# Smaller first transfers, a turned second layer in the last step, and mixing by output chunk

### Which function is being tuned?

```python
# x: (2, 1024, 256) f32; two stages, each with a residual
x = x + moe(x, cond)
x = x + mix(x, cond)

def moe(x, cond):        # E = 4 experts, H = 1024, top 2 for each batch entry
    w_be = ...           # router: segment means of x, cond -> softmax -> top 2 weights
    mask = ones(E, L); mask[1, 341:682] = 0; mask[2, :341] = 0
    out = 0
    for e in range(E):
        h = gelu(x @ ew1[e] + eb1[e])
        out += w_be[:, e] * mask[e] * (h @ ew2[e] + eb2[e])
    return out + gelu(x @ sw1 + sb1) @ sw2 + sb2

def mix(x, cond):
    w = weight * cond[:, None, :] / 16              # (b, 256, 256)
    w = w * rsqrt(sum(w * w, axis=2) + 1e-8)
    E = x.reshape(b, 256, 1024)                     # four consecutive tokens make one row
    return einsum('boi,bil->bol', w, E).reshape(b, 1024, 256)
```

### Which lines change?

In the beginning the 512 KB of the first group's tokens come as two transfers of 256 KB, and the first weights as 128 KB, 128 KB and 256 KB pieces; DVE does both parts of the first weight chunk (POOL did one), and the first chunk's matmuls are put in another order.

In the last step the second layer has the tokens on the output's partitions: pieces of `h` are the stationary operand (128x128), the weights the moving one (128x256), so that a chunk has twelve matmuls of 256 columns in place of six of 512. The expert's weight and mask can then no longer be applied per column at the end, and are applied to `h` instead: ACT writes `h_hi` scaled, in three segments, and DVE `h_lo` from gelu, coefficient and `h_hi`. The sums of the earlier steps are transposed at the start of the last step, copied to `last_sums`, and added by DVE when the second layer is done. The last group's two halves (`r`) get through the second layer one after the other at the end, and each is then mixed by output chunk. For this four banks are needed for the rows, so that `hid` has two banks instead of four in the last step, and `conv(2)` comes after the last `first`.

```diff
 assert -(-HEAD // R) == D - WRIST // R
 
 
-PARTS = [(0, 0, RH, 6), (0, RH, RH, 7), (1, 0, RH, 10), (1, RH, 1, T_LAST), (1, RH + 1, 1, T_LAST)]
+
+PARTS = [(0, 0, RH, 6), (0, RH, RH, 7), (1, 0, RH, 10)]
+
+
+LAST = [(r, oc) for r in range(RH) for oc in range(DC)]
+LAST_BY_SP, LAST_BY_ACT = LAST[:-1], LAST[-1]
 
 H_RING, HID_RING, G_RING = 4, 4, 3
-WARM_UPS = 10
+WARM_UPS = 7
 LAG = 3
 
...
-            return {0: mlp[1], 1: mlp[0], 2: mlp[0], 3: mlp[0], 4: hid[2:]}[k][ic]
+            return {0: mlp[1], 1: mlp[0], 2: mlp[0]}[k][ic]
 
         def t_all(k, ic):
             return t_bank(k, ic)[:, 0:PARTS[k][2] * D]
 
-        def conv_bank(k, oc):
-            return {3: hid[oc], 4: mlp[1][oc]}[k] if k > 2 else t_bank(k, oc)
+
+        def last_rows(r, ic):
+            return (mlp[1] if r == 0 else hid[2:])[ic][:, 0:D]
+
+        def last_conv(r, oc):
+            return (hid if r == 0 else mlp[0])[oc][:, 0:D]
+
+
...
         @block.sync
         def _(sp):
-            sp.dma_start(acc[:, 0], xt[:, 0]).then_inc(x_landed[0], 16)
-            sp.dma_start(w1_raw[:, 2:4], w1s[:, 2:4]).then_inc(sw1_landed[1], 16)
+            for c in range(DC):
+                sp.dma_start(acc[:, 0, c], xt[:, 0, c]).then_inc(x0_landed[c], 16)
+            for k in (1, 2):
+                a, z = W1_CHUNKS[k]
+                sp.dma_start(w1_raw[:, a:z], w1s[:, a:z]).then_inc(sw1_landed[k], 16)
             sp.dma_start(sm[:], small).then_inc(small_landed, 16)
-            sp.dma_start(w1_raw[:, 4:6], w1s[:, 4:6]).then_inc(sw1_landed[2], 16)
             sp.dma_start(w2_raw[:, 0:2], w2s[:, 0:2]).then_inc(sw2_landed[0], 16)
-            sp.dma_start(w1_raw[:, 6:8], w1s[:, 6:8]).then_inc(sw1_landed[3], 16)
+            for k in (3, 4):
+                a, z = W1_CHUNKS[k]
+                sp.dma_start(w1_raw[:, a:z], w1s[:, a:z]).then_inc(sw1_landed[k], 16)
             sp.dma_start(w2_raw[:, 2:8], w2s[:, 2:8]).then_inc(sw2_landed[1], 16)
             for g in range(1, GROUPS):
                 sp.dma_start(acc[:, g], xt[:, g]).then_inc(x_landed[g], 16)
@@ -274,7 +307,11 @@
                     sp.wait_ge(y_ready, DC * k + oc + 1)
                     sp.dma_start(out[b, oc, :, r * D:(r + rs) * D],
                                  acc[:, 2 * b + r // RH, oc, in_rows(r, rs)]).then_inc(stored, 16)
-            sp.wait_ge(stored, 16 * DC * len(PARTS))
+            for m, (r, oc) in enumerate(LAST_BY_SP):
+                sp.wait_ge(y_ready, DC * len(PARTS) + m + 1)
+                sp.dma_start(out[B - 1, oc, :, (RH + r) * D:(RH + r + 1) * D],
+                             acc[:, GROUPS - 1, oc, last_cols(r)]).then_inc(stored, 16)
+            sp.wait_ge(stored, 16 * DC * (len(PARTS) + RH))
...
-
-            a, z = W1_CHUNKS[0]
-            pool.wait_ge(sw1_hi_ready[0], 1)
-            g.tensor_tensor(w1_lo[:, 0, a:z], w1_raw[:, a:z], w1_hi[:, 0, a:z], ALU.subtract).then_inc(sw1_ready[0], 1)
...
-            act.dma_start(w1_raw[:, 0:2], w1s[:, 0:2]).then_inc(sw1_landed[0], 16)
+            act.dma_start(w1_raw[:, 0:1], w1s[:, 0:1]).then_inc(sw1_landed[0], 16)
...
             def high_x(grp):
-                act.wait_ge(x_landed[grp], 16)
+                if grp > 0:
+                    act.wait_ge(x_landed[grp], 16)
                 for c in range(DC):
+                    if grp == 0:
+                        act.wait_ge(x0_landed[c], 16)
                     nc.scalar.activation(x_hi[:, grp, c], acc[:, grp, c], ACT.Copy).then_inc(x_hi_ready[grp], 1)
 
             def high_w1(k):
                 a, z = W1_CHUNKS[k]
-                act.wait_ge(sw1_landed[a // 2], 16)
+                act.wait_ge(sw1_landed[k], 16)
                 nc.scalar.activation(w1_hi[:, 0, a:z], w1_raw[:, a:z], ACT.Copy).then_inc(sw1_hi_ready[k], 1)
...
+            def keep_last_sums(_):
+                for r in range(RH):
+                    for c in range(IC):
+                        act.wait_ge(last_turned, IC * r + c + 1)
+                        nc.scalar.activation(last_sums[:, r, c], last_rows(r, c), ACT.Copy).then_inc(last_sums_ready, 1)
+
+            def scale_high(n):
+                act.wait_ge(gelu_ready, n + 1)
+                act.wait_ge(h_used, n - H_RING + 1)
+                for s, _, _, i0, i1 in pieces(1):
+                    k = (SLOTS - 1) * SEG + s
+                    last = nc.scalar.activation(of_block(h_hi[:, n % H_RING], i0, i1), of_block(gelu[:, n % G_RING], i0, i1),
+                                                ACT.Copy, scale=coef[:, B - 1, k:k + 1])
+                last.then_inc(h_scaled, 1)
+
             high_x(0)
-            high_w1(1)
             high_w1(2)
 
             after = {(0, 0): [(high_w1, 3), (high_w2, 0)], (0, 1): [(high_w1, 4)], (0, 2): [(high_w2, 1)],
                      (0, 3): [(high_w2, 2)], (0, 4): [(high_x, 1)], (0, 5): [(high_w2, 3)],
                      (1, 0): [(high_x, 2)], (1, 3): [(high_x, 3)],
-                     (8, 5): [(copy_rows, 0)], (9, 5): [(copy_rows, 1)], (11, 5): [(copy_rows, 2)]}
+                     (8, 5): [(copy_rows, 0)], (9, 5): [(copy_rows, 1)], (11, 1): [(keep_last_sums, 0)], (11, 5): [(copy_rows, 2)]}
...
-                    nc.scalar.activation(gelu[:, n % G_RING], hid[n % HID_RING][:], ACT.Gelu_apprx_tanh,
+                    nc.scalar.activation(gelu[:, n % G_RING], hid_bank(n)[:], ACT.Gelu_apprx_tanh,
                                          bias=by).then_inc(gelu_ready, 1)
+                    if t == T_LAST:
+                        scale_high(n)
...
-            copy_rows(3)
-            copy_rows(4)
+            for r in range(RH):
+                for c in range(IC):
+                    act.wait_ge(last_rows_added, IC * r + c + 1)
+                    nc.scalar.activation(rows_hi[:, c, last_cols(r)], rows[:, c, last_cols(r)], ACT.Copy).then_inc(last_hi_ready, 1)
+            act.wait_ge(y_ready, DC * (len(PARTS) + RH))
+            r, oc = LAST_BY_ACT
+            act.dma_start(out[B - 1, oc, :, (RH + r) * D:(RH + r + 1) * D],
+                          acc[:, GROUPS - 1, oc, last_cols(r)]).then_inc(stored, 16)
...
             def low_x(grp):
                 for c in range(DC):
-                    dve.wait_ge(x_hi_ready[grp], c + 1)
-                    v.tensor_tensor(x_lo[:, grp, c], acc[:, grp, c], x_hi[:, grp, c], ALU.subtract).then_inc(x_lo_ready[grp], 1)
+                    low_x_chunk(grp, c)
+
+            def high_w1(k):
+                a, z = W1_CHUNKS[k]
+                dve.wait_ge(sw1_landed[k], 16)
+                v.tensor_copy(w1_hi[:, 0, a:z], w1_raw[:, a:z]).then_inc(sw1_hi_ready[k], 1)
 
             def low_weights(n, j):
                 u = n % 2
@@ -602,12 +671,23 @@
                 else:
                     v.tensor_tensor(w2_lo[:, u, q], w2_raw[:, q], w2_hi[:, u, q], ALU.subtract).then_inc(w2_ready, 1)
 
+
+            def scale_low(n):
+                dve.wait_ge(h_scaled, n - HC * T_LAST + 1)
+                for s, _, _, i0, i1 in pieces(1):
+                    k = (SLOTS - 1) * SEG + s
+                    last = v.scalar_tensor_tensor(out=of_block(h_lo[:, n % H_RING], i0, i1),
+                                                  in0=of_block(gelu[:, n % G_RING], i0, i1), scalar=coef[:, B - 1, k:k + 1],
+                                                  in1=of_block(h_hi[:, n % H_RING], i0, i1), op0=ALU.mult, op1=ALU.subtract)
+                last.then_inc(h_ready, 1)
+
             v.memset(run_sum[:], 0.0).then_inc(dve_step, 1)
             chain[0] += 1
-            a, z = W1_CHUNKS[0]
-            dve.wait_ge(sw1_landed[0], 16)
-            v.tensor_copy(w1_hi[:, 0, a:z], w1_raw[:, a:z]).then_inc(sw1_hi_ready[0], 1)
-            low_x(0)
+            high_w1(0)
+            low_w1(0)
+            low_x_chunk(0, 0)
+            high_w1(1)
+            low_x_chunk(0, 1)
             low_w1(1)
             low_w1(2)
...
-                    if n >= H_RING:
-                        dve.wait_ge(h_used, n - H_RING + 1)
-                    dve.wait_ge(gelu_ready, n + 1)
-                    v.tensor_copy(h_hi[:, n % H_RING], gelu[:, n % G_RING]).then_inc(h_hi_ready, 1)
-                    dve.wait_ge(h_hi_ready, n + 1)
-                    v.tensor_tensor(h_lo[:, n % H_RING], gelu[:, n % G_RING], h_hi[:, n % H_RING],
-                                    ALU.subtract).then_inc(h_ready, 1)
+                    if t == T_LAST:
+                        scale_low(n)
+                    else:
+                        if n >= H_RING:
+                            dve.wait_ge(h_used, n - H_RING + 1)
+                        dve.wait_ge(gelu_ready, n + 1)
+                        v.tensor_copy(h_hi[:, n % H_RING], gelu[:, n % G_RING]).then_inc(h_hi_ready, 1)
+                        dve.wait_ge(h_hi_ready, n + 1)
+                        v.tensor_tensor(h_lo[:, n % H_RING], gelu[:, n % G_RING], h_hi[:, n % H_RING],
+                                        ALU.subtract).then_inc(h_ready, 1)
...
-            add_step(T_LAST, 0)
```

(163 more changed lines are left out.)

3 lines of the change are left out of this document (removed).

### What does the profiler show before the change?

The page is one execution under the profiler, slowest core; times in us unless marked ns, Lnnn a source line. Parts: engine busy times, 40 slices in busy tenths (PEclk is TensorE's granted clock), DMA queues, the critical chain, the costliest instruction groups (busy, mean ns, idle before and its releaser), DMA issues.

```text
span 276.3 us, 3758 instructions
## 1 busy us (share of the span) xinstructions
PE 270.2 (98%) x1282; PEld 228.4 (83%) x1282; DVE 181.5 (66%) x373; ACT 110.5 (40%) x198; POOL 23.0 (8%) x64
## 2 busy tenths in 40 slices
PE   7999999999999999999999999999999999999984
PEld 6788888788788888888888888889999888888764
DVE  2895879463698489866468566469887664455364
ACT  4754232221565654444444412256536122123203
POOL 3400000248600000000100000000000000000000
PEclk9999999999999999999999999999999999999999
DMA  6930000004303402140001230000020010000022
GB/s 197 395 135 2 0 1 2 0 1 155 154 12 140 155 0 89 69 155 0 2 2 45 113 152 2 2 4 2 2 78 2 20 58 2 2 4 0 2 76 76
DMA packets 5214, 15.96 MB, mean 58 GB/s; under 512 B 1216, under 2 KB 1728, under 8 KB 4160
## 3 DMA queue, kind: packets, MB, share of 16 engines
q1 hardware_dynamic: 5040, 15.26, 15.2%
q10 hardware_dynamic: 144, 0.26, 0.3%
HBM read 13.42 MB, written 2.10 MB: 56 GB/s over the span
## 4 chain that ended last, share of the span: by engine, by line
PE 95%; DMA 2%; DVE 1%; ACT 0%; issue 0%; DVEq 0%
PE mlp L656 16%; PE mlp L658 16%; PE mlp L657 16%; PE hid L762 15%; PE hid L756 15%; PE hid L759 15%; DMA acc<-in_xt_dram 2%; PE mlp L694 1%; DVE x_lo L594 0%; DVE acc L577 0%; PE hid L656 0%; ACT x_hi L385 0%; DVE acc L552 0%; PE hid L658 0%; PE hid L657 0%
## 5 line engine op out<-in xcount | busy, mean ns | idle before, releaser
L631 DVE CAST h_hi<-gelu 128x512 fp32r<-128x512 f32 x96 | 40.9, 426 | 77.8 <-ACT gelu L456 77.5
L456 ACT ACTIVATE gelu<-hid,b 128x512 f32<-128x512 f32 x64 | 44.0, 689 | 99.5 <-PE hid L762 99.5
L756 PE MATMUL hid<-x_hi,w_hi 128*128 128x512 f32 (+1 forms) x192 | 73.2, 381 | 0.0
L759 PE MATMUL hid<-x_hi,w_lo 128*128 128x512 f32 (+1 forms) x192 | 72.8, 379 | 0.1
L762 PE MATMUL hid<-x_lo,w_hi 128*128 128x512 f32 (+1 forms) x192 | 72.7, 379 | 0.1
L658 PE MATMUL mlp<-h_hi,w_lo 128*128 128x512 f32 (+1 forms) x192 | 72.6, 378 | 0.0
L657 PE MATMUL mlp<-h_lo,w_hi 128*128 128x512 f32 (+1 forms) x192 | 72.6, 378 | 0.0
L656 PE MATMUL mlp<-h_hi,w_hi 128*128 128x512 f32 (+1 forms) x192 | 72.5, 378 | 0.0
L633 DVE TENSOR_TENSOR h_lo<-gelu,h_hi 128x512 fp32r<-128x512 f32 x96 | 67.1, 699 | 3.3
L762 PEld LDWEIGHTS hid<-x_lo,w_hi 128*128 128x128 f32 x192 | 36.0, 188 | 6.7 <-DVE x_lo L594 0.4
L759 PEld LDWEIGHTS hid<-x_hi,w_lo 128*128 128x128 f32 x192 | 36.1, 188 | 6.6 <-POOL w_lo L307 0.4
(11 more groups left out here) (116 smaller groups left out, 136.3 us busy)
## 6 DMA issues: line engine op xcount, KB each, us to landing
w_raw<-in_w1e_dram SPq DMA_DIRECT2D x4, 1024.0 KB, 4.8
w_raw<-in_w2e_dram SPq DMA_DIRECT2D x4, 1024.0 KB, 5.1
acc<-in_xt_dram SPq DMA_DIRECT2D x4, 512.0 KB, 10.3
out_dram<-acc SPq DMA_DIRECT2D x6, 256.0 KB, 2.1
w_raw<-in_w1s_dram SPq DMA_DIRECT2D x3, 256.0 KB, 7.3
w_raw<-in_w2s_dram SPq DMA_DIRECT2D x1, 768.0 KB, 9.1
out_dram<-acc SPq DMA_DIRECT2D x4, 128.0 KB, 1.9
w_raw<-in_w1s_dram ACTq DMA_DIRECT2D x1, 256.0 KB, 4.5
```

Of the source, the lines that this page charges most:

```text
L456: nc.scalar.activation(gelu[:, n % G_RING], hid[n % HID_RING][:], ACT.Gelu_apprx_tanh, bias=by).then_inc(gelu_ready, 1)
L631: v.tensor_copy(h_hi[:, n % H_RING], gelu[:, n % G_RING]).then_inc(h_hi_ready, 1)
L756: nc.tensor.matmul(to, w1_hi[:, w, j, c], m_hi, start=(c == 0), stop=False)
L759: nc.tensor.matmul(to, w1_lo[:, w, j, c], m_hi, start=False, stop=False)
```

### How fast was the old version?

| | before |
|---|---|
| time, median of 3 (range) | 278.26 us (278.01 to 278.31) |
| the profiled execution: its time, its span | 278.53 us, 276.3 us |
| granted TensorE clock, mean | 0.998 |
| PE busy | 270.2 us (98%) |
| DVE, ACT, POOL busy | 181.5, 110.5, 23.0 us |
| PE's share of the chain that ended last | 95% |
| ACT gelu 128x512, one | 689 ns |
| ACT bias add on 128x170, mean of its group | 392 ns |
| ACT copy of 128x512 out of PSUM | 594 to 598 ns |
| DVE multiply and add on 128x170 out of PSUM, mean of its group | 343 ns |
| DVE cast, subtract on 128x512 (one chunk's split) | 426 + 699 ns |

### What was predicted before the run?

PE was taken to bound the kernel, with gains only at its two ends: 278.3 us less 1.5 at the end and 0.9 at the start gives 275.9 us, 8 in 10 between 274.8 and 277.7.

### Faster or slower?

Run time went down by 0.51%.

The changed kernel took 276.72 us in the median of four executions (276.30 to 277.21), against 278.16 us before (278.01 to 278.31): a ratio of 0.9949, 95% interval 0.9935 to 0.9962, or 1.4 us less. The executions of the changed kernel spread over 0.9 us, those of the kernel before over 0.3 us.

The account below looks back on a forecast made before the run.

Parts of the forecast that it names:

- That PE bounds the kernel and only its two ends can gain: Whole kernel: PE is busy for 98% of the span, so gains come only at the ends, where PE waits for others.
- The tail: Last second-layer to last mixing matmul: 5.8 us shrink to 24 matmuls at 0.119 us, 2.9 us, a gain of 2.9 us.
- The price inside the last step: PE in the last step: eight transposes cost 0.8 to 1.2 us more and the 256-column matmuls 0.4 us.
- The eight transposes: Last step on PE: at most 0.1 to 0.15 us each, 0.8 to 1.2 us that used to lie in the tail.
- The halved matmuls: Last step on PE: 96 matmuls of 256 columns at 0.119 us instead of half of 0.23 us, costing 0.4 us.
- the end, predicted 1.5 us: End of the kernel: the shorter tail less the added PE work in the last step, net gain about 1.5 us.
- The start, predicted 0.9 us "in full": Second hidden chunk begins about 0.9 us sooner than 8.06 us; PE has work from there on, so all counts.
- The way to the other side: Last eight chunks: longer chain, two hidden banks, PE waits about 0.5 us each, ending at 279.5 us; chance of slower 0.11.
- The 1.9 us estimated for ACT: Last step, each chunk: scaled copies about 1.2 us beside the 0.69 us gelu, against 2.7 us of matmuls; ACT keeps up.

### Why was the prediction right in its direction and 0.8 us too hopeful?

Predicted were 275.9 us, between 274.8 and 277.7; measured were 276.72 us against 278.16 before, and 276.54 against 278.09 when both were taken again.

The sure part of the gain is the end of the kernel. With the new last step and the old start it took 277.30 us against 278.09, 0.8 us less, and its slowest execution (277.47 us) was faster than the fastest before (278.00). The other 0.6 to 0.8 us come from the new start, but only beside the new end: together they took 276.54 to 276.72 us in the median, while the new start alone took 278.10 us, no change. What the start adds also varies with the execution, from nothing to 1.2 us (277.43 to 276.08 us against 277.30). Predicted was a gain of 2.4 us, 1.5 from the end and 0.9 from the start. By the times the end fell short of that by 0.7 us, the start by 0.1 to 0.3 us.

**That PE bounds the kernel and only its two ends can gain: right.** Between the start and the last step the gelus keep one distance to those of the kernel before, within 0.02 us, in all of steps 4 to 10, for the new start alone, the new end alone and three executions with both; whatever was won by step 1 arrived at the last step in full. Inside the first step it is not so: in one execution of the changed kernel the third chunk began 1.17 us sooner than before (8.30 against 9.47), but PE had to wait once more, at 12.5 us, for the low part of later weights, and 0.89 us were left.

**The tail, predicted 2.9 us shorter: measured 2.5.** From the last second-layer to the last mixing matmul passed 5.77 us, after the change 3.25. The mechanism held: weighted add and transposes are gone from it, and the first half's mixing covers the second half's add and split. What was mis-sized is the rest: the sum took 24 matmuls without a gap, but the second half's split ends 0.3 us after the first half's mixing (270.49 to 270.93 instead of one distance of 0.12). Of the 2.5 us the stagger of the halves carries 1.0: with both halves taken through the last chunks together the time rose from 276.3 to 277.3 us and the tail to 4.23 us. The other 1.5 us come with the turned second layer, whose sums need neither the weighted add (1.0 us) nor a transpose behind it. This split was measured for the stagger and follows by subtraction for the rest. The mixing by output chunk is a side matter: with the old order put back the kernel took 276.43 us instead of 276.31, and 0.04 us of that stand in the traces behind the last matmul.

**The price inside the last step, predicted 1.2 to 1.6 us: measured 1.7.** The eight transposes cost 0.90 us, as the sum had it (0.8 to 1.2). The halved matmuls cost more than the 0.4 us of the sum. 48 of them start between 263.44 and 269.06 us, 0.1196 us apart, so a pair takes 0.2392 us; in the kernel before a 512-column matmul takes 0.2267 us (31 starts from 237.78 to 244.58 us). That is 0.0125 us more for each of the step's 48 pairs, 0.6 us. The error was in reading 0.23 us as the distance of the wide ones; at two digits the rounding was as large as the term. The rest of the step took another 0.2 us that no row assigns. The Trainium skill, "TensorE: Matmul & The Clock Gate", section "Back-to-back issue gap", gives for an isolated matmul a part that grows with the columns and a fixed 2.5 ns, and a fixed part is what makes narrow matmuls dearer. The trace agrees on the form but not on the size: the line through 226.7 and 119.6 ns for 512 and 256 columns leaves 0.418 ns for a column and 12.5 ns fixed, in this stream where each matmul has its own weight load.

**So the end, predicted 1.5 us: 1.05 us by the traces, 0.8 us by the time** of the end alone. These 1.05 us include 0.23 us behind the last mixing matmul (3.32 us to 3.09), a stretch that the sum left as it was. In the profile of the end alone the start happened to be 0.21 us later, which is most of the difference between the two figures.

**The start, predicted 0.9 us "in full": this is the step that failed.** The second hidden chunk did begin 0.9 us sooner, at 7.17 us against 8.06, and the two subtractions that held it took 0.68 us each, with nothing on POOL beside them, instead of 1.79 us together. (The parts of the new start were only run together, so what each of them is worth is not shown.) That PE has work from there on did not hold: the third chunk's weights, one of the transfers that now stand behind a split one, landed near 8.1 us in one profiled execution (PE waited 0.79 us, and the steps behind were 0.15 us later than before the change) and by 6.2 us in another of the same kernel (no wait, 0.89 us earlier than before). The prediction followed the chain only to the next chunk and took the landings as fixed. With that one transfer issued about 0.9 us earlier and from ACT's queue it landed at 5.6 us, and the five times drew together, 276.07 to 276.39 us, where the ten of the changed kernel lie between 276.08 and 277.43. The two profiles and this cure show that the late landing cost the profiled execution its gain; that it is also the cause in the other executions near 277 us is likely, but they have no profile. The Trainium skill, "DMA: Bandwidth & Descriptors", section "Queues, rings and completion order", says that each DMA engine takes turns between the queues that have work, packet by packet. The run on ACT's queue is in keeping with it: the second half of the tokens, on the other queue, landed at 5.36 us instead of 4.61.

A second thing moves the start, and the prediction left it out: the clock of TensorE, which in these traces rises to its full level only at some point of the first 8 us. With the third chunk's weights issued early in both, one execution had full clock from 4.8 us and one, the slowest of eight, only from 7.6 us. In the later one the second chunk began at 7.78 us instead of 7.13, with the other engines level within 0.13 us, and all of steps 1 to 8 were 0.55 us later. In the two profiles of the changed kernel full clock came at 6.4 and at 6.9 us and the second chunk began at 6.91 and at 7.17 us. The third chunk of the later one had to wait for its weights in any case.

Why the same order of transfers ends at 6.2 us once and at 8.1 us another time was not settled, nor why the new start alone, 0.35 us shorter by the median of its spans (275.95 against 276.3), shows no gain in its times.

**The way to the other side, PE waiting half a microsecond in each of the last chunks for the longer chain on ACT: did not come.** ACT took 0.7 us for the gelu and 1.1 us for three scaled copies in each chunk, 1.8 us against 2.7 us of matmuls, and two hidden banks were enough: PE has no such wait in the profile. The 1.9 us estimated for ACT was right. The price put on this way was too low by its own terms: 275.9 us and eight waits of half a microsecond make 279.9 us, not 279.5.

### What carries over to other kernels?

When a kernel is bound by one engine from its first transfer to its last store, look at the two ends, and follow each of them over several chunks: what makes the first chunk early shifts the wait to the transfer behind it. Here one early issue of that transfer was worth 0.2 to 0.4 us in the median, and none of nine executions with it (either order of mixing) was over 276.5 us. A start that no longer waits for data is also open to the clock: the matmuls that used to be hidden behind a wait then stand in the path. At the end, finish the last tile in two parts one after the other, so that the first part's matmuls cover the second part's work on the other engines (1.0 us here). Run the parts of a change alone and together: here 0.8 us and nothing made 1.4 to 1.55 us. Narrow matmuls are paid for: take their distance with three digits, from the starts of a long row of them.

### What was not expected of the hardware?

- In the changed kernel the first chunk's matmuls start 0.43 us apart (5.22, 5.65, 6.07, 6.50), which is 512 columns at 1.2 GHz, and from 6.9 us on 0.23 us apart, near the 2.4 GHz level, although PE had done 14 warm-up matmuls from 1.52 us on. The profile shows a granted clock of 1.00 in all of these stretches, but only because the trace has no record of the clock so early: its first one, of full clock, begins at 6.93 us. In the other profiles with the same 14 warm-ups it begins at 4.83, 5.56, 6.39, 7.16 and 7.57 us, with the 20 warm-ups of the old start at 5.50 and 7.12 us, and in each the starts are at the closer distance from there on. The earliest and the latest, 2.7 us apart, belong to the same start, and about half a microsecond is lost between them. With the old start the later rise cost nothing that shows: the third chunk began 0.21 us later, and the tokens had landed 0.22 us later.
- One and the same program had one transfer of 256 KB land 4.1 us after its issue in one execution and 6.0 us in another (6.2 and 8.1 us in the span).
- The time exceeds the span by 1.8 us in most executions, but by 2.6 us in two of the twelve with the start alone (278.49 and 278.61 us with spans of 275.9 and 276.0) and by 2.7 us in one of the kernel before (279.02 and 276.3).
